# A graph network on one core: the source one-hot built in two buffers, the work of each iteration reordered, and the degrees summed on ScalarE

## The chip, the core and the metric

The kernel runs on one core of a Trainium2 chip. The metric is the device time of one execution in microseconds (us); "before" is the median of three runs, 1054.37 us.

## What is computed

A graph with 3125 nodes of 128 features and 53125 edges (sorted by their target `dst`) with 32 features each. The nodes are normalised, and two message steps follow. In each, every edge joins its source's row, its target's row and its own features, goes through a two-layer perceptron, and the results are summed over the edges of each target:

```python
h = jnp.maximum(_layernorm(x, axis=-1), 0.0)
for _ in range(MESSAGE_STEPS):          # 2
    h_i = h[ei]                         # ei = src
    h_j = h[ej]                         # ej = dst, sorted
    edge_input = jnp.concatenate([h_i, h_j, edge_attr], axis=-1)
    m_ij = jax.nn.relu(edge_input @ We1 + be1) @ We2 + be2
    m = jax.ops.segment_sum(m_ij, ej, num_segments=N)
    h = h + m
out = x + h + bias
```

## The kernel before

**The algebra.** The first layer is linear, so the kernel projects the nodes once: table P holds `h @ We1[0:128]` (for sources), Q `h @ We1[128:256]` (for targets). An edge then needs a row of P, a row of Q and its own 32 features. The second layer is linear too, so the relu'd messages are summed first and multiplied by `We2` per node; the bias `be2` enters times the node's degree, for which each node's edges are counted (in step 0 only, `deg_one`). From step 0 to step 1 the tables are updated with the product of the two layers (`w21`), so `h` itself is never stored.

**The stages.** An opening loads, normalises and projects the nodes. Then come the two message steps of 104 groups of 512 edges each, written as 26 iterations of four groups (u = 0 to 3), the middle ones a hardware loop. In iteration i from LAG = 3 on, one tile of 128 nodes is finished too (table rows of the next step, or rows of the output), 23 in the iterations and the last two behind them.

**A group.** Sync (SP) loads the group's source indices, its targets in a row broadcast over 64 partitions, its edge features and a window of 64 rows of Q. All targets of a group lie within 64 nodes. ScalarE makes the picks in two passes (`build_picks`, L438 and L441): |target − node| and then relu(1 − that), a one-hot of the 64 window nodes against 512 edges. TensorE multiplies picks, features and a row of ones by window, weights and bias (`pre_activation`, L567). The row of P comes in another way: GpSimd gathers 128 rows in one indirect DMA (`windowed_group`, L333), four for a group with u = 0 or 2, three for u = 1 or 3. The fourth of these is fetched by TensorE: P is held in SBUF as three bf16 parts whose sum is fp32, and a one-hot of 3200 nodes against 128 edges, multiplied with it, picks the rows (`fetch_rows`, L577, 25 matmuls of 384 columns). That one-hot, `src_onehot`, is built by VectorE in two halves (`build_src_onehot`, L793), the first for u = 0 or 2, the second for u = 1 or 3, and the fetch follows in halves. TensorE spreads the ids for it over the partitions (`spread_ids`, L585). There is one buffer `src_onehot`, so a half is rebuilt when the fetch of the same half of two groups ago has ended. VectorE joins the three parts (`join_rows`, L800), adds gathered rows and TensorE's product (`add_gathered`, L823), ScalarE applies the relu (`relu_group`, L445), VectorE builds a one-hot of each edge's target within the window (`build_sum_onehot`, L809), TensorE sums the messages over it (`sum_messages`, L597) and VectorE adds the sum to the node's column of `msgT` (`add_messages`, L837). In step 0 four more matmuls with a vector of ones sum the same one-hot to the window's degrees (L603), which VectorE adds to `deg_one` (L835).

**The order.** It is written out by hand on each engine, with semaphores between them. TensorE at place u: the edge matmuls of group u, the fetch's half u, the sum of group u − 2; at u = 3 a node tile's update stands ahead (`update_tiles`, L620 and L621), and the next ids behind the edge matmuls. VectorE at place u works on the join, the add of group u − 1, the one-hot for u + 1 and the messages of u − 3; a finished tile of step 1's table is split into its three parts at u = 3 (`split_tiles`, L773, L775, L777) and the tile is finished at the end of the iteration (`finish_tiles`, L854 and L864). ScalarE at place u makes the picks of u + 2, then the relu of u; at u = 3 it first sends the finished tile (`send_tiles`) and makes its first part (L465). GpSimd's gathers of a group wait for the add of the group four places ago, which empties their buffer. Before all this, in step 0, VectorE splits all of P (`split_first`, seven batches), and adds x and relu(norm) for the output (`keep_residual`, L843).

## Time and profile before

| | us |
|---|---|
| median of three runs (1054.32 to 1054.76) | 1054.37 |
| the profiled execution | 1054.37 |
| its span in the profile | 1052.4 |
| TensorE busy in it | 941.6 (89%) |
| VectorE | 551.5 (52%) |
| ScalarE | 443.4 (42%) |
| GpSimd | 705.3 (67%) |

The span runs from the first to the last instruction; about 2 us of the time lie around it. Busy time counts an engine's instructions, not its waits for semaphores or DMAs. A timeline row gives the start, the length, the engine (PE is TensorE, DVE VectorE, ACT ScalarE, POOL GpSimd), the kernel's line, what is written and read, the number of instructions merged into the row, and in brackets how long the engine was idle before and what ended that. The ends of matmuls are modelled. Neighbouring instructions of an engine may overlap a little, so the distance from start to start is the safer number.

### The profile page before, as it was taken

What the parts mean: (1) busy time and instruction counts of PE and PEld (TensorE: products, weight loads), DVE (VectorE), ACT (ScalarE), POOL (GpSimd) and SP (SyncE); (2) the same over time, 40 slices, a digit from 0 to 9 for tenths busy, and PEclk for the clock granted to TensorE, in tenths of its full rate; (3) what the DMA queues carried; (4) which work ended last, traced back from release to release, by engine and by line L of the source; (5) the groups of instructions that cost most, each with busy time, mean ns of one, the idle gap of its engine ahead of it and who ended that gap; (6) DMA issues with size and microseconds to landing.
All of it is one profiled execution on the core that took longest, in us unless ns stands there. A gap on an engine that the chain in (4) does not pass through costs nothing.

```text
span 1052.4 us, 25792 instructions
## 1 busy us (share of the span) xinstructions
PE 941.6 (89%) x6782; PEld 719.8 (68%) x6782; DVE 551.5 (52%) x1262; ACT 443.4 (42%) x786; POOL 705.3 (67%) x753
## 2 busy tenths in 40 slices
PE   4399999999999999999997998999999999999997
PEld 4277777777777767767674776777777777777775
DVE  6455564565555555556554554555545454555543
ACT  5524443443443443443442443443434444444432
POOL 6547766666666766666642777777777777677771
PEclk9699999999999999999996999999999999999998
DMA  6433433343333433433331434444434444444430
GB/s 177 108 79 105 108 99 100 103 104 96 104 102 97 104 101 100 103 98 103 104 83 46 104 105 107 113 108 111 109 103 108 107 108 106 104 101 110 107 98 23
DMA packets 118421, 106.63 MB, mean 101 GB/s; under 512 B 53623, under 2 KB 86781, under 8 KB 118397
## 3 DMA queue, kind: packets, MB, share of 16 engines
q1 hardware_dynamic: 82492, 52.75, 18.7%
q0 software_dynamic: 23296, 47.76, 18.1%
q10 hardware_dynamic: 12608, 5.84, 1.9%
q8 instruction: 11, 0.18, 0.1%
q14 instruction: 14, 0.11, 0.0%
HBM read 98.04 MB, written 8.19 MB: 101 GB/s over the span
## 4 chain that ended last, share of the span: by engine, by line
PE 59%; DVE 13%; issue 10%; DVEq 6%; ACT 4%; DMA 3%; ACTq 2%; POOL 2%; POOLq 0%; SPq 0%
PE bank L577 33%; PE bank L567 10%; PE bank L597 9%; DVE src_onehot L793 6%; DVEq L828 4%; DVE gath L800 3%; DMA gath<-p_tab,src_idx 2%; POOL gath L333 2%; PE bank L620 2%; PE bank L621 2%; ACT lhs L438 1%; ACT lhs L441 1%; PE bank L603 1%; PE bank L522 1%; DMA src_idx<-src_groups 1%
## 5 line engine op out<-in xcount | busy, mean ns | idle before, releaser
L333 POOL DMA_INDIRECT gath<-p_tab,src_idx x728 | 689.1, 947 | 319.9 <-issue 210.1
L577 PE MATMUL bank<-p_parts,src_onehot 128*128 128x384 bf16 x2600 | 461.6, 328 | 59.6 <-DVE src_onehot L793 53.7
L577 PEld LDWEIGHTS bank<-p_parts,src_onehot 128*128 128x128 bf16 x2600 | 245.1, 98 | 224.4 <-issue 75.1
L445 ACT ACTIVATE act_in<-act_in 128x512 f32<-128x512 f32 x208 | 130.3, 626 | 454.1 <-DVE act_in L823 450.1
L800 DVE TENSOR_REDUCE gath<-bank 128x128 f32<-128x384 f32 x104 | 58.0, 557 | 417.9 <-PE bank L577 380.8
L567 PE MATMUL bank<-rhs,lhs 97*128 97x128 f32 x1664 | 238.5, 287 | 20.6 <-DVE p_parts L777 12.1
L567 PEld LDWEIGHTS bank<-rhs,lhs 97*128 97x128 f32 x1664 | 203.0, 192 | 38.3 <-ACT lhs L441 18.5
L597 PEld LDWEIGHTS bank<-onehot,act_in 128*128 128x128 f32 x1664 | 214.2, 193 | 18.3 <-issue 2.6
L597 PE MATMUL bank<-onehot,act_in 128*128 128x64 f32 x1664 | 210.2, 270 | 4.7 <-issue 2.4
L793 DVE TENSOR_TENSOR src_onehot<-bank,node_ids 128x1536 bf16<-128x1536 bf16 x208 | 203.2, 978 | 0.0
L438 ACT ACTIVATE lhs<-dst_rows,window_neg 64x512 f32<-64x512 int32 x208 | 147.2, 708 | 34.9 <-DVE tile_out L864 34.9
L823 DVE TENSOR_TENSOR act_in<-bank,gath 128x512 f32<-128x512 f32 x208 | 142.5, 685 | 31.8 <-DVE gath L800 15.2
L441 ACT ACTIVATE lhs<-lhs 64x512 f32<-64x512 f32 x208 | 131.0, 630 | 6.6
L809 DVE TENSOR_TENSOR onehot<-rel,bank 128x256 f32<-128x256 f32 x208 | 84.7, 408 | 3.0 <-issue 3.0
L837 DVE TENSOR_TENSOR msgT<-msgT,bank 128x64 f32 x208 | 42.9, 206 | 2.9 <-PE bank L597 2.6
L603 PE MATMUL bank<-onehot,ones 128*1 128x64 bf16 x416 | 29.1, 191 | 0.0
L465 ACT ACTIVATE p_parts<-tile_out 128x128 f32 (+1 forms) x23 | 7.1, 310 | 50.4 <-issue 47.2
L451 ACT ACTIVATE deg_tile<-deg_one 2x128 f32 (+1 forms) x46 | 14.2, 308 | 30.1 <-DVE msgT L837 29.6
L835 DVE TENSOR_TENSOR deg_one<-deg_one,bank 1x64 f32 x104 | 20.8, 200 | 3.2 <-PE bank L603 3.2
L603 PEld LDWEIGHTS bank<-onehot,ones 128*1 128x1 bf16 x416 | 15.1, 82 | 7.0
L585 PE MATMUL bank<-ident,fetch_ids 128*128 128x128 bf16 x106 | 15.0, 222 | 1.5 <-ACT bank L428 1.5
L620 PE MATMUL bank<-w,msg_tile 128*128 128x256 f32 x46 | 16.1, 431 | 0.0
(83 smaller groups left out, 259.1 us busy)
## 6 DMA issues: line engine op xcount, KB each, us to landing
dst_rows<-dst_row SPq DMA_DIRECT2D x208, 128.0 KB
lhs<-edge_t SPq DMA_DIRECT2D x208, 64.0 KB
gath<-p_tab,src_idx POOLq DMA_INDIRECT x728
rhs<-q_tab SPq DMA_DIRECT2D x208, 32.0 KB
src_idx<-src_groups SPq DMA_DIRECT2D x208, 2.0 KB
p_tab<-base_tab SPq DMA_DIRECT2D x6, 256.0 KB, 2.2
q_tab<-base_tab SPq DMA_DIRECT2D x6, 256.0 KB, 3.2
p_tab<-tile_out ACTq DMA_DIRECT2D x23, 64.0 KB
```

What stands on the lines that cost most here:

```text
L333: nc.gpsimd.indirect_dma_start(gath[:, u, j, :], None, p_tab[s], bass.IndirectOffsetOnAxis(ap=src_idx[:, u, j:j + 1], axis=0)).then_inc(ga ...
L438: nc.scalar.activation(picks, dst_rows[:, u, :], ACT.Abs, bias=window_neg[:, bass.ds(k, 1)]).then_inc(dst_far_ready, 1)
L441: nc.scalar.activation(picks, picks, ACT.Relu, bias=1.0, scale=-1.0).then_inc(picks_built, 1)
L445: nc.scalar.activation(act_in[:, u, :, :], act_in[:, u, :, :], ACT.Relu).then_inc(relu_done, 1)
L567: last = nc.tensor.matmul(bank[PRE_BANK[u]][:, j * C:(j + 1) * C], lhs[:, u, j * P:(j + 1) * P], rhs[:, u, :], start=True, stop=True)
L577: last = nc.tensor.matmul(fetched, src_onehot[:, t, :], p_parts[s][:, t, :, :].rearrange("p k c -> p (k c)"), start=(t == 0), stop=(t == N ...
L597: last = nc.tensor.matmul(m[:, 0:WINDOW], act_in[:, u, j, :], onehot[:, u, j, :], start=(j == 0), stop=(j == TILES - 1))
L603: last = nc.tensor.matmul(m[0:1, WINDOW:2 * WINDOW], ones[:, :].bitcast(bf16)[:, 1:2], half, start=(j == 0), stop=(j == TILES - 1))
L793: nc.vector.tensor_tensor(src_onehot[:, t0:t1, :], src_ids[u // SPREAD].unsqueeze(1).to_broadcast([P, t1 - t0, P]), node_ids[:, t0:t1, :]. ...
L800: nc.vector.tensor_reduce(gath[:, PE_GROUPS[f], TILES - 1, :], fetched.rearrange("p (k c) -> p c k", k=PARTS), AX.X, ALU.add).then_inc(row ...
L809: nc.vector.tensor_tensor(onehot[:, u, :, :], rel[:, bass.ds(k, 1), :].rearrange("p g j -> p (g j)").unsqueeze(2) .to_broadcast([P, TILES, ...
L823: nc.vector.tensor_tensor(act_in[:, u, :, :].rearrange("p j c -> p (j c)"), bank[PRE_BANK[u]][:, :], gath[:, u, :, :].rearrange("p j c -> ...
```

## The change

1. The source one-hot gets a second buffer: u = 0 and 1 use `src_onehot`, u = 2 and 3 a piece of `hT` read as bf16. A half is rebuilt when the fetch of four groups ago has ended.
2. VectorE's order within an iteration changes: at place u it builds the source one-hot of u + 1 first, then the sum one-hot of u, then adds group u − 1, and joins the fetched rows last; at u = 3 the split of a tile and the next iteration's first one-hot follow the join.
3. `accum_out` makes ScalarE's second pick pass also sum each window node's picks over the 512 edges into a column `deg_cols`; in step 0 one fp32 matmul of that column with a 64x64 identity turns it into a row, in place of the four matmuls with ones. The pass waits until that column's last reader has ended.
4. The first iteration fetches nothing: GpSimd gathers four tiles for each of its groups. VectorE's first split runs inside that iteration, and ScalarE's part copies and its setting of `deg_one` follow the picks of the first two groups.
5. The folding of the two layers' weights moves into the opening; `w2` and a column of `be2` are loaded by ScalarE's queue.
6. The edge matmuls alternate between two PSUM banks instead of three. The residual is added per tile, in step 1, ahead of the finished tile.

```diff
-PRE_BANK = [0, 1, 2, 1]
-BANK_LAG = [4, 2, 4, 2]
+PRE_BANK = [0, 1, 0, 1]
+BANK_LAG = 2
+SPLIT_AT = [range(0, 2), range(2, 4), range(4, 6), range(6, 7)]
...
+        src_onehots = [src_onehot[:, :, :],
+                       hT[:, 0:NP // 2].bitcast(bf16).rearrange("p (t e) -> p t e", t=NODE_TILES)]
...
-                for j in range(by_dma[u]):
+                for j in range(TILES if first and s == 0 else by_dma[u]):
...
+            act.dma_start(w2[:, :], we2).then_inc(w2_in, 16)
+            act.dma_start(be2_col[:, :], be2.rearrange("o c -> c o")).then_inc(w2_in, 16)
...
+                if s == 0 and not first:
+                    act.wait_ge(msgs_summed, done - U + 1)
-                nc.scalar.activation(picks, picks, ACT.Relu, bias=1.0, scale=-1.0).then_inc(picks_built, 1)
+                nc.scalar.activation(picks, picks, ACT.Relu, bias=1.0, scale=-1.0,
+                                     accum_out=deg_cols[:, u:u + 1] if s == 0 else None).then_inc(picks_built, 1)
...
                 for u in range(2):
                     build_picks(0, 0, u, True)
+                act.wait_ge(p_staged, len(BATCHES))
+                for t0, n in BATCHES:
+                    part_first(t0, n)
+                set_degrees()
...
                 if s == 0:
-                    for j in range(TILES):
-
-                        half = onehot[:, u, j, :].bitcast(bf16).rearrange("p (n two) -> p n two", two=2)[:, :, 1]
-                        last = nc.tensor.matmul(m[0:1, WINDOW:2 * WINDOW],
-                                                ones[:, :].bitcast(bf16)[:, 1:2], half,
-                                                start=(j == 0), stop=(j == TILES - 1))
+                    last = nc.tensor.matmul(m[0:1, WINDOW:2 * WINDOW], deg_cols[:, u:u + 1], ident[0:WINDOW, 0:WINDOW],
+                                            start=True, stop=True)
...
-            def build_src_onehot(s, i, u, first):
+            def build_src_onehot(s, i, u):
...
-                if u >= SPREAD or not first:
-                    dve.wait_ge(rows_fetched, U * (s * ITERS + i) + u - SPREAD + 1)
+                dve.wait_ge(rows_fetched, U * (s * ITERS + i) + u - U + 1)
...
             def windowed_iteration(s, i, first, tile, first_tile=False, last=False):
+                opening = first and s == 0
                 for u in range(U):
-                    if u < U - 1:
-                        build_sum_onehot(s, i, u, first and s == 0)
-                    if u == U - 1 and tile and not first_tile and s < STEPS - 1:
-                        split_tiles(s, i - LAG - 1)
+                    if u < U - 1 and not opening and not (first and u + 1 < SPREAD):
+                        build_src_onehot(s, i, u + 1)
+                    build_sum_onehot(s, i, u, opening)
+                    if opening:
+                        split_first(SPLIT_AT[u])
                     if u >= 1 or not first:
                         seq = s * GROUPS + i * U + u - 1
                         it = rows_before(s, i + (u >= 1), (u - 1) % U)
-                        if u in PE_GROUPS:
-                            join_rows(s, i, PE_GROUPS.index(u))
-                        add_gathered(s, seq, it, (u - 1) % U, first and s == 0)
-                    elif u in PE_GROUPS:
+                        add_gathered(s, seq, it, (u - 1) % U, opening)
+                    if u in PE_GROUPS and not opening:
                         join_rows(s, i, PE_GROUPS.index(u))
-                    if u < U - 1 and not (first and s > 0 and u + 1 < SPREAD):
-                        build_src_onehot(s, i, u + 1, first and s == 0)
-                    if u == U - 1:
-                        if not last:
-                            build_src_onehot(s, i + 1, 0, False)
-                        else:
-                            dve.wait_ge(src_spread, s * ITERS + i + 2)
-                        build_sum_onehot(s, i, u, first and s == 0)
+                    if u == U - 1 and tile and not first_tile and s < STEPS - 1:
+                        split_tiles(s, i - LAG - 1)
+                    if u == U - 1 and not (last and s == STEPS - 1):
+                        build_src_onehot(s, i + 1, 0)
...
+                dve.wait_ge(deg_ready, 1)
+                dve.wait_ge(msg_zero, 1)
+                dve.wait_ge(q_prod, len(BATCHES))
...
                     add_messages(s, bases[0], (s + 1) * GROUPS - 3, (GROUPS - 3) % U, False)
+                    if s < STEPS - 1:
+                        for u in range(1, SPREAD):
+                            build_src_onehot(s + 1, 0, u)
                     add_gathered(s, s * GROUPS + GROUPS - 1, rows_before(s, ITERS, U - 1), U - 1, False)
```

How the order of instructions moves, at the three places that matter. On VectorE, at u = 3 of step 0's loop. Before: the last operation of the split, the join, the add of the group (L823) and the next source one-hot (L793), then the sum one-hot and the messages:

```order
L777 TENSOR_TENSOR p_parts<-rest,p_parts 128x128
L799 REGISTER_ALU
L800 TENSOR_REDUCE gath<-bank 128x128
L802 REGISTER_ALU
L817 REGISTER_ALU
L823 TENSOR_TENSOR act_in<-bank,gath 128x512
L789 REGISTER_ALU
L791 REGISTER_ALU
L793 TENSOR_TENSOR src_onehot<-bank,node_ids 128x1536
L809 ISA
L809 TENSOR_TENSOR onehot<-rel,bank 128x256
```

With the change (the same place in step 0's last iteration, which is written out and so has fewer register rows):

```order
L833 TENSOR_TENSOR onehot<-rel,bank 128x256
L847 TENSOR_TENSOR act_in<-bank,gath 128x512
L824 TENSOR_REDUCE gath<-bank 128x128
L798 TENSOR_TENSOR rest<-tile_out,p_parts 128x128
L800 TENSOR_SCALAR p_parts<-rest 128x128
L802 TENSOR_TENSOR p_parts<-rest,p_parts 128x128
L817 TENSOR_TENSOR src_onehot<-bank,node_ids 128x1536
L852 TENSOR_LOAD base_all
L852 ISA x2
```

The sum one-hot and the add moved ahead of the join (L824), and the split's three operations moved behind it, ahead of the next source one-hot (L817).

On TensorE, at u = 0 and 1 of step 0's first loop (L567 and now L592 the edge matmuls, L577 and L602 the fetch, L597 and L622 the sum). Before:

```order
L567 MATMUL bank<-rhs,lhs 128x128 x4
L575 REGISTER_ALU
L577 MATMUL bank<-p_parts,src_onehot 128x384 x12
L591 REGISTER_ALU
L597 MATMUL bank<-onehot,act_in 128x64 x4
L603 MATMUL bank<-onehot,ones 1x64 x4
```

With the change:

```order
L592 MATMUL bank<-rhs,lhs 128x128 x4
L600 REGISTER_ALU
L602 MATMUL bank<-p_parts,src_onehot 128x384 x12
L619 REGISTER_ALU
L622 MATMUL bank<-onehot,act_in 128x64 x4
L625 MATMUL bank<-ident,deg_cols 1x64
```

Only the degrees' four matmuls became one; the order stayed.

On ScalarE, behind the staging of the tables in the opening. Before:

```order
L371 ACTIVATE base_tab<-bank 128x128
L413 ACTIVATE deg_one<-iota_part 2x3200
L416 ACTIVATE w2T<-bank 128x128
L418 ACTIVATE tail_rows<-tail_rows 1x128
L420 ACTIVATE w<-bank 128x256
L421 ACTIVATE be<-bank 1x256
L426 ACTIVATE ident<-ident 128x128
L427 ACTIVATE fetch_ids<-fetch_src 128x54
L428 ACTIVATE bank<-window_ids 128x64
```

With the change:

```order
L441 ACTIVATE lhs<-dst_rows,window_neg 64x512
L446 ACTIVATE lhs,deg_cols<-lhs 64x512
L441 ACTIVATE lhs<-dst_rows,window_neg 64x512
L446 ACTIVATE lhs,deg_cols<-lhs 64x512
L383 ACTIVATE p_parts<-base_tab 128x4x128 x6
L383 ACTIVATE p_parts<-base_tab 128x128
L430 ACTIVATE deg_one<-iota_part 2x3200
L502 ACTIVATE ident<-ident 128x128
L503 ACTIVATE fetch_ids<-fetch_src 128x54
```

The setting of `deg_one`, and the part copies that stood between the staging copies, moved behind the picks of two groups; the weights' copies left this place.

## Rows read from the trace of the kernel before

**Rows 1.** TensorE's timeline in an iteration of step 0 (columns as told above).

```profile
402.68 1.16 PE L567 MATMUL bank<-rhs,lhs 97*128 97x128 f32 x8 [0.37 <-ACT lhs L441]
403.67 2.28 PE L577 MATMUL bank<-p_parts,src_onehot 128*128 128x384 bf16 x13
...
416.02 1.00 PE L597 MATMUL bank<-onehot,act_in 128*128 128x64 f32 x8
416.95 0.28 PE L603 MATMUL bank<-onehot,ones 128*1 128x64 bf16 x4
417.16 1.16 PE L567 MATMUL bank<-rhs,lhs 97*128 97x128 f32 x8
418.69 2.12 PE L577 MATMUL bank<-p_parts,src_onehot 128*128 128x384 bf16 x12 [0.37 <-DVE src_onehot L793]
...
422.23 0.49 PE L567 MATMUL bank<-rhs,lhs 97*128 97x128 f32 x2 [0.38 <-ACT lhs L441]
```

**Rows 2.** VectorE's timeline in the same iteration.

```profile
410.62 0.27 DVE L773 TENSOR_TENSOR rest<-tile_out,p_parts 128x128 f32<-128x128 f32 x1
...
411.43 0.29 DVE L777 TENSOR_TENSOR p_parts<-rest,p_parts 128x128 f32 x1
416.22 0.56 DVE L800 TENSOR_REDUCE gath<-bank 128x128 f32<-128x384 f32 x1 [4.50 <-PE bank L577]
417.00 0.69 DVE L823 TENSOR_TENSOR act_in<-bank,gath 128x512 f32<-128x512 f32 x1 [0.22 <-DVE gath L800]
417.61 0.94 DVE L793 TENSOR_TENSOR src_onehot<-bank,node_ids 128x1536 bf16<-128x1536 bf16 x1
...
419.06 0.41 DVE L854 TENSOR_TENSOR tile_out<-bank,base_tab 128x256 f32<-128x256 f32 x1
```

**Rows 3.** GpSimd's timeline in step 1: its first, two later, its last.

```profile
569.03 1.04 POOL L333 DMA_INDIRECT gath<-p_tab,src_idx  x1 [24.81 <-DMA p_tab<-tail_out]
...
896.39 0.94 POOL L333 DMA_INDIRECT gath<-p_tab,src_idx  x1 [0.90 <-DVE act_in L823]
...
914.50 0.95 POOL L333 DMA_INDIRECT gath<-p_tab,src_idx  x1 [0.92 <-DVE act_in L823]
...
1030.60 0.94 POOL L333 DMA_INDIRECT gath<-p_tab,src_idx  x1 [0.30 <-issue]
```

**Rows 4.** TensorE's timeline in step 1, the fetch at u = 0.

```profile
896.56 2.12 PE L577 MATMUL bank<-p_parts,src_onehot 128*128 128x384 bf16 x12 [0.72 <-DVE src_onehot L793]
```

**Rows 5.** GpSimd's timeline in step 0, a gather beside the split of a tile.

```profile
410.83 0.95 POOL L333 DMA_INDIRECT gath<-p_tab,src_idx  x1 [0.30 <-issue]
```

**Rows 6.** Groups by line: count, then busy us, mean ns, idle before.

```profile
L441 ACT ACTIVATE lhs<-lhs 64x512 f32<-64x512 f32 x208 | 131.0, 630 | 6.6
...
L809 DVE TENSOR_TENSOR onehot<-rel,bank 128x256 f32<-128x256 f32 x208 | 84.7, 408 | 3.0 <-issue 3.0
...
L377 ACT ACTIVATE p_parts<-base_tab 128x512 bf16<-128x512 f32 (+1 forms) x7 | 4.0, 579 | 0.0
```

**Rows 7.** Timelines of the opening, of four engines.

```profile
32.90 2.85 ACT L413 ACTIVATE deg_one<-iota_part 2x3200 f32<-2x3200 f32 x1
...
39.28 0.69 DVE L773 TENSOR_TENSOR rest<-base_tab,p_parts 128x512 f32<-128x512 f32 x1 [14.23 <-ACT bank L428]
...
39.60 1.19 POOL L333 DMA_INDIRECT gath<-p_tab,src_idx  x1 [0.30 <-issue]
...
52.00 0.95 DVE L793 TENSOR_TENSOR src_onehot<-bank,node_ids 128x1536 bf16<-128x1536 bf16 x1
...
71.05 2.12 PE L577 MATMUL bank<-p_parts,src_onehot 128*128 128x384 bf16 x12 [0.19 <-DVE src_onehot L793]
```

**Rows 8.** Busy time by stretch: PE, PEld, DVE, ACT, POOL, PEclk, DMA share, GB/s.

```profile
40.00:60.00 20.00, 7.89 (x44) 5.75 (x44) 16.84 (x25) 3.07 (x5) 3.84 (x4) 0.61 0.17 44
```

**Rows 9.** The chain of waits: from a gather's issue to its landing.

```profile
585.38 3.41 DMA gath<-p_tab,src_idx
```

**Rows 10.** VectorE's timeline, the last group's add.

```profile
1041.16 0.69 DVE L823 TENSOR_TENSOR act_in<-bank,gath 128x512 f32<-128x512 f32 x1
```

More of the change, by code:

```diff
@@ L208, in rows_before @@
         def rows_before(s, i, u):
-            return by_dma[u] * (s * ITERS + i)
+            first = s == 0 and isinstance(i, int) and i == 0
+            return by_dma[u] * (s * ITERS + i) + (0 if first else TILES - by_dma[u])
         def outside_flag(eng):
@@ L563, in pre_activation @@
                 pe.wait_ge(picks_built, done + 1)
[L564 to L565 removed]
+                if not first or u >= BANK_LAG:
+                    pe.wait_ge(sum_done, done - BANK_LAG + 1)
                 for j in range(TILES):
@@ L636, in windowed_iteration @@
                         spread_ids(i + 1)
-                    if not (first and s > 0 and u < SPREAD):
-                        fetch_rows(s, i, u, first)
+                    if not first or (s > 0 and u >= SPREAD):
+                        fetch_rows(s, i, u)
                     if u >= 2 or not first:
@@ L979, in _ @@
                 dve.wait_ge(msg_zero, 1)
-                keep_residual()
+                dve.wait_ge(pool_norm_done, sum(dve_share(n) < n for _, n in BATCHES))
+                keep_residual(0, NODE_TILES, x_sb[:, :, :])
                 dve.wait_ge(residual_kept, 1)
```

131 lines of the change are left out of this document (69 added, 62 removed).

## The prediction, made before the changed kernel had run

> **What bounds the kernel now.** I read the page's counts first, then the groups by line, then the timelines of one steady iteration in either message step, then the two ends of the program. TensorE is busy for 89% of the span and GpSimd, which gathers, for 67% (the table above), so both have to be followed. An iteration is four groups of 512 edges, and in step 0 it lasts 422.23 − 402.68 = 19.55 us [rows 1]. In it TensorE stands still four times: twice about 0.37 us until VectorE has built the source one-hot (the row at 418.69), twice about as long until ScalarE has the picks (402.68, 422.23). The true gaps are a little larger than the rows' idle, as a matmul's end is modelled: unhindered, the fetch follows 0.99 us after the start of the edge matmuls (402.68 to 403.67), at 418.69 it follows after 1.53, so that wait is worth 0.54.
>
> The loop that sets the 19.55 runs like this. At 416.02 (call it T) the fetch that completes a row ends. VectorE joins the rows, adds a group, builds the next one-hot, adds up and finishes a tile at T + 3.04 [rows 2]; ScalarE is released by that, sends the tile, makes its picks, and TensorE goes on at T + 6.21 [rows 1]. From there to the next T are 19.55 − 6.21 = 13.34 us of TensorE's own work with one more one-hot wait in it.
>
> Step 1 has an iteration of 914.50 − 896.39 = 18.11 us [rows 3]. TensorE waits there 0.72 us for a one-hot, twice in an iteration [rows 4], so it has some 16.6 us of work. GpSimd issues a gather every 0.95 + 0.30 = 1.25 us [rows 5], and 14 of them in an iteration: 17.5 us. GpSimd waits only 0.90 − 0.30 us in step 1's iteration [rows 3]. So step 1 has 0.6 us to give per iteration and no more: **the gathers are the next bound**. They go from 569.03 to 1030.60 + 0.94 = 1031.54 [rows 3], 462.5 us, and 364 gathers at 1.25 are 455.2.
>
> **The change, part by part.** The sum is made against the profiled execution, 1054.37 us with a span of 1052.4, which is also the median of the three runs.
>
> *Two one-hot buffers and the new order, step 0.* The wait at the third fetch of an iteration goes, since that one-hot is now built ahead of the join, in the other buffer: −0.53. The one-hot for the next iteration is still built behind the join, and by the new order the tile's split stands between them, where the add of the group stood. The add took 0.61 from start to start (417.00 to 417.61), the split 1.10 (410.62 to 411.43, and 0.29) [rows 2]. So this one-hot comes 0.49 later. VectorE finishes the tile only 0.16 later, as the sum one-hot of 0.33 no longer stands ahead of it. ScalarE, released by that, lets TensorE go on at T + 6.37.
>
> *Degrees by ScalarE and one matmul.* On TensorE four bf16 matmuls of 0.21 us in all (416.95 to 417.16 [rows 1]) become one fp32 matmul of the same 64 columns, in two passes. Bounds from the rows: as fast as two of the four, 0.11, or as slow as two passes of the message sum, a quarter of 0.93 (416.02 to 416.95), 0.23. I take 0.15, so −0.06 a group, −0.12 in the stretch of the loop behind T + 6.37. On ScalarE the second pick pass (0.63 us [rows 6]) also adds up along its row. No row shows what that costs: from nothing, as the pass reads the same elements, to another small ScalarE instruction, 0.29. I take 0.15, and it lies on the path to TensorE: T + 6.52. The pass now also waits for the sum of four groups ago, and behind it on ScalarE stands the relu of two groups ago; that sum has ended by T + 1.1, long before the picks that matter, so I cost it at nothing. Step 0's iteration: 6.52 + 13.34 − 0.53 − 0.12 = 19.2, against 19.55: −0.34, for 22 iterations with a split **−7.5**. The three without it (one of them with a tile) lose both one-hot waits and fall to TensorE's own 16.6 to 18: **−2.8**. The gathers, at 17.5, bound neither.
>
> *The opening.* Before, VectorE splits seven batches from 39.28 to 52.00, only then does TensorE begin, and iteration 1's first fetch stands at 71.05 [rows 7]. Now the first iteration fetches nothing and gathers 16 tiles. But VectorE may not start before the degrees are set. ScalarE has staged everything at 32.90 [rows 7]; two more DMA issues and three small copies ahead of that make it 33.9. Then come two groups' picks (4 passes, 2.6), the seven part copies (7 × 0.58 less their overlaps, 3.6 [rows 6]) and the 2.85 of the degrees' row: 43.0. VectorE then needs 12.7 for the split, 1.5 for four sum one-hots (0.41 each less overlap) and 1.9 for three adds [rows 2, 6], 59.1. TensorE's fourth edge matmuls wait for the second add, then follow the next ids, a sum and iteration 1's first matmuls, at the lower clock (0.61 of the full one was granted from 40 to 60 [rows 8]): fetch at about 64.5, **−6.5**. At full clock it would be −8.5; if ScalarE's chain is later by 3 us, −3.5. The fold of the weights, moved into the opening, adds about 1 us of TensorE in waits and is in the 33.9.
>
> *Between the steps.* The last group's add comes behind the split and a one-hot of step 1 (1.10 and 0.95), partly hidden by the picks ScalarE makes first: **+1.0**. What VectorE saves later there lies beside the first gathers.
>
> *Step 1.* TensorE needs about 16.6, VectorE and ScalarE less, so gathers run without a pause: 462.5 − 455.2 = **−7.3**. And the end moves up behind them. Before, the kernel ends 1052.4 − 1031.5 = 20.9 after the last gather's issue, because TensorE is two groups behind. Now the last add waits only for its gather: a gather has landed 3.4 us after its issue began [rows 9], 2.5 after its end, and from that add to the end are 1052.4 − 1041.16 = 11.2 [rows 10]. So 13.7: **−7.2**. The residual add, taken apart into one of 128x128 per tile, costs VectorE 0.3 an iteration, which has 7 us free.
>
> That last piece meets a rule. A gather takes 0.95 at 410.83 [rows 5], while VectorE runs the split's subtraction, two SBUF operands of 128x128 at 410.62 [rows 2]; but at 39.60, beside the subtraction and conversion of 128x512, one takes 1.19 [rows 7]. The Trainium skill (GPSIMD Engine Reference, Key points) says that GpSimd shares its SBUF interfaces with VectorE, with contention for instructions in a 2-port mode or with two SBUF inputs. By it the residual adds would slow gathers exactly where they are the bound; the small case in steady state does not bear it out, the big one does.
>
> Sum: −6.5 − 2.8 − 7.5 + 1.0 − 7.3 − 7.2 = −30.3, so **1024 us**. The smallest change that a measurement of this kernel can tell is about 0.2%, 2 us.
>
> **Rivals.** *A, step 0 also comes down to the gathers' pace.* If the split's 1.10 hides (the one-hot would have to be ready near T + 2.1) and ScalarE follows, iterations are 17.6, another 1.6 × 22 = −35: 989. For it: there is TensorE time of only 17.8 in it. Against: VectorE's order is fixed, the split stands ahead. 7%.
>
> *B, step 0 gains nothing.* If the summing pass costs 0.29 and the fp32 matmul 0.23, and the one-hot delay reaches the next iteration's picks, iterations stay at 19.5 or go up to 19.8, +7.5 to +14 on the forecast: 1031 to 1038. For it: the one-hot really comes later, and ScalarE's chain is the tail of the loop. 17%.
>
> *C, gathers slowed in step 1.* 23 residual adds, each lengthening one gather by 1.19 − 0.95 = 0.24: +5.5, 1030. 6%.
>
> *D, slower: ScalarE's summing pass.* It stands in every group ahead of TensorE's picks and on the path through T + 6.5. Gains outside step 0's loop are 22.8 us (all terms but the −7.5), so it decides from an iteration of 19.55 + 22.8 / 22 = 20.6, that is from a pass of 0.63 + 1.5 = 2.2 us instead of my 0.78. At 3 us each iteration is 21.4 and the time 1073. For it: no row shows such a pass. Against: the elements are the same 512. 3%.
>
> *E, the second buffer does nothing*, since VectorE is in order and its one-hots stay behind the joins. Then the −0.53 goes, and with it 12 us in step 0, and TensorE in step 1 keeps 17.4, still inside the gathers: 1036. The order of instructions speaks against it for every second one-hot. 4%.
>
> **How the numbers follow.** The forecast's own case has 63% and reaches, by its bounds (opening ±3, pass and matmul −4 to +5, step 1's tail ±3), from 1014 to 1033. The range takes in B, C and E and leaves out A and D: 1008 to 1038. Everything but D and a slice of B is faster: 0.95; within 0.2%: 0.02; slower 0.03.
>
> **What would show it.** In the new profile: step 1's gathers 1.25 apart with no wait for VectorE, and about 455 us from first to last; the end 14 us behind the last; step 0's iteration near 19.2, with TensorE waiting about 1 us for the one-hot behind the split and none at the third fetch; ScalarE's second pass near 0.78; the degree matmul near 0.15; iteration 1's first fetch near 64.5. The prediction is wrong if step 0's iteration lies below 18.5 or above 19.6, if gathers in step 1 pause, or if the summing pass is over 1 us.

## The result, and the profile after

The changed kernel takes **1039.72 us**, median of 4 runs (1037.08 to 1042.08), beside 1054.51 us for the kernel before on the same chip: a ratio of 0.9859, 95% interval 0.9835 to 0.9883. That is faster by 15 us (1.4%), half of the 30 that were forecast, and just outside the range. The profiled execution took 1039.71 us with a span of 1037.9.

The counts of the page, of the changed kernel:

```profile
PE 943.1 (91%) x6522; PEld 717.8 (69%) x6522; DVE 568.5 (55%) x1279; ACT 447.8 (43%) x890; POOL 706.7 (68%) x755
...
PEclk9779999999999999999997899999999999999998
```

I cut the execution at four places that both traces have, to see where the time lies. First the opening's end, step 0's last fetch and step 1's first and last gather, in the timelines of TensorE and GpSimd:

```profile
62.84 2.82 PE L602 MATMUL bank<-p_parts,src_onehot 128*128 128x384 bf16 x12
...
550.74 2.27 PE L602 MATMUL bank<-p_parts,hT 128*128 128x384 bf16 x13
```

```profile
569.94 0.94 POOL L339 DMA_INDIRECT gath<-p_tab,src_idx  x1 [27.41 <-DMA p_tab<-tail_out]
...
1023.27 0.94 POOL L339 DMA_INDIRECT gath<-p_tab,src_idx  x1 [0.30 <-issue]
```

In the kernel before, step 0's last fetch began at 550.54, and the other places are in [rows 3, 7]. The pieces:

| piece (us) | before | after | change | predicted |
|---|---|---|---|---|
| to iteration 1's first fetch | 71.05 | 62.84 | −8.2 | −6.5 |
| from there to step 0's last fetch | 479.5 | 487.9 | **+8.4** | **−10.3** |
| to step 1's first gather | 18.5 | 19.2 | +0.7 | +1.0 |
| step 1's gathers, with the last | 462.5 | 454.3 | −8.2 | −7.3 |
| from there to the end | 20.9 | 13.7 | −7.2 | −7.2 |

Four pieces came as forecast, within 1.7 us. Step 0's loop did not: it became slower, and the 18.7 us between +8.4 and −10.3 are more than the whole miss of 15.8 us between the two sums (−14.5 measured, −30.3 forecast). Of the 18.7, 0.7 lie in the three iterations without a split (125.36 − 71.05 = 54.3 us before, 115.04 − 62.84 = 52.2 now, −2.1 for a forecast of −2.8), and 18.0 in the 22 with one.

**What its iteration does now.** TensorE's timeline in an undisturbed iteration (T, the end of the fetch that completes a row, is 409.75):

```profile
409.75 1.00 PE L622 MATMUL bank<-onehot,act_in 128*128 128x64 f32 x8
410.68 0.27 PE L625 MATMUL bank<-ident,deg_cols 64*1 64x64 f32 x2
410.88 1.16 PE L592 MATMUL bank<-rhs,lhs 97*128 97x128 f32 x8
413.15 2.12 PE L602 MATMUL bank<-p_parts,src_onehot 128*128 128x384 bf16 x12 [1.11 <-DVE src_onehot L817]
...
416.72 1.16 PE L592 MATMUL bank<-rhs,lhs 97*128 97x128 f32 x8 [0.41 <-ACT lhs L446]
```

VectorE's in the same stretch:

```profile
409.95 0.56 DVE L824 TENSOR_REDUCE gath<-bank 128x128 f32<-128x384 f32 x1 [4.81 <-PE bank L602]
410.85 0.29 DVE L798 TENSOR_TENSOR rest<-tile_out,p_parts 128x128 f32<-128x128 f32 x1 [0.34 <-DVE gath L824]
411.29 0.35 DVE L800 TENSOR_SCALAR p_parts<-rest 128x128 f32 x1 [0.15 <-DVE rest L798]
411.79 0.29 DVE L802 TENSOR_TENSOR p_parts<-rest,p_parts 128x128 f32 x1
412.00 0.95 DVE L817 TENSOR_TENSOR src_onehot<-bank,node_ids 128x1536 bf16<-128x1536 bf16 x1
412.90 0.21 DVE L859 TENSOR_TENSOR deg_one<-deg_one,bank 1x64 f32 x1
413.04 0.20 DVE L861 TENSOR_TENSOR msgT<-msgT,bank 128x64 f32 x1
413.41 0.42 DVE L877 TENSOR_TENSOR tile_out<-bank,base_tab 128x256 f32<-128x256 f32 x1 [0.17 <-issue]
```

Read them together. Before, TensorE stood still in three pieces of 0.36 to 0.38 us: two for a one-hot (at 408.45 and 418.69) and one for the picks (402.68 and 422.23 in [rows 1] are the same place, one iteration apart). The row at 408.45, and the windows of one iteration before and of one now (TensorE's busy time comes first behind the length):

```profile
408.45 2.12 PE L577 MATMUL bank<-p_parts,src_onehot 128*128 128x384 bf16 x12 [0.36 <-DVE src_onehot L793]
```

```profile
402.68:422.23 19.55, 18.44 (x136) 13.80 (x136) 10.68 (x26) 8.19 (x16) 13.24 (x14) 1.00 0.39 101
```

```profile
393.45:413.15 19.70, 18.25 (x129) 13.57 (x129) 10.95 (x27) 8.24 (x19) 13.26 (x14) 1.00 0.41 100
```

That is 1.11 us of idle time in three pieces before, and some 1.5 in two now, of 1.11 and 0.41. The first piece is the wait for the one-hot behind the split, which is begun at T + 2.25 where it was at T + 1.59 [rows 2]. VectorE begins to finish the tile at T + 3.66, where it did at T + 3.04, and TensorE goes on at T + 6.97, where it was at T + 6.21 [rows 1].

**And the clock falls behind it.** In five of the 22 iterations with a split the granted clock falls: four of them take 20.8 us from first fetch to first fetch, the others 19.1 to 20.1, and the fifth is step 0's last, where TensorE also waits 1.32 us for VectorE's add at 538.43, a wait that the iterations before it do not have (what causes it is open). This is the wait in one of the four, and then the windows of the iteration before it, of that one, and of most of step 0's loop (busy time of each engine, then the granted clock, the DMA share, GB/s):

```profile
272.64 3.71 PE L602 MATMUL bank<-p_parts,src_onehot 128*128 128x384 bf16 x12 [1.20 <-DVE src_onehot L817]
```

```profile
252.70:272.40 19.70, 18.24 (x128) 13.56 (x128) 10.95 (x27) 8.24 (x19) 13.28 (x14) 1.00 0.40 100
272.40:293.30 20.90, 19.75 (x128) 14.10 (x128) 10.99 (x28) 8.24 (x19) 13.90 (x15) 0.92 0.39 97
...
80.00:535.00 455.00, 425.31 (x2952) 314.58 (x2951) 250.76 (x594) 187.75 (x432) 307.46 (x325) 0.98 0.40 100
```

The twelve matmuls take 3.71 us instead of 2.12, as most of them run at the lower of the two levels, 1.2 GHz, before 2.4 comes back. In the kernel before, the same 455 us were granted the full clock throughout:

```profile
80.00:535.00 455.00, 430.76 (x3188) 323.23 (x3189) 247.00 (x599) 190.34 (x346) 310.91 (x329) 1.00 0.39 102
```

### The profile page after: what moved, and what is told of

Its sections match the earlier page's. It is cut to its first block, busy times and chain, and to the rows that moved or that the text cites. A ratio compares the mean times of both kernels' runs of the same rounds, so it can differ in the third digit from the quotient of the medians.

```text
span 1037.9 us, 25463 instructions
## 1 busy us (share of the span) xinstructions
PE 943.1 (91%) x6522; PEld 717.8 (69%) x6522; DVE 568.5 (55%) x1279; ACT 447.8 (43%) x890; POOL 706.7 (68%) x755
## 3 DMA queue, kind: packets, MB, share of 16 engines
q1 hardware_dynamic: 82204, 52.68, 19.1%
## 4 chain that ended last, share of the span: by engine, by line
PE 41%; DMA 23%; issue 10%; DVE 8%; POOL 8%; ACT 4%; DVEq 3%; ACTq 2%; SPq 1%; POOLq 0%
PE bank L602 19%; DMA gath<-p_tab,src_idx 17%; PE bank L592 10%; POOL gath L339 8%; DMA src_idx<-src_groups 6%; PE bank L622 6%; PE bank L641 2%; PE bank L642 2%; DVEq L852 1%; DVE gath L824 1%; DVE act_in L847 1%; PE bank L625 1%; ACT lhs L441 1%; DVE rest L798 1%; DVE p_parts L800 1%
## 5 line engine op out<-in xcount | busy, mean ns | idle before, releaser
L592 PE MATMUL bank<-rhs,lhs 97*128 97x128 f32 x1664 | 243.4, 291 | 32.7 <-DVE act_in L847 13.1
L602 PE MATMUL bank<-p_parts,src_onehot 128*128 128x384 bf16 x1275 | 235.6, 337 | 29.5 <-DVE src_onehot L817 23.6
L592 PEld LDWEIGHTS bank<-rhs,lhs 97*128 97x128 f32 x1664 | 206.9, 195 | 57.6 <-ACT lhs L446 18.8
L622 PEld LDWEIGHTS bank<-onehot,act_in 128*128 128x128 f32 x1664 | 216.3, 194 | 18.6 <-issue 5.7
L602 PE MATMUL bank<-p_parts,hT 128*128 128x384 bf16 x1275 | 224.7, 327 | 0.0
L622 PE MATMUL bank<-onehot,act_in 128*128 128x64 f32 x1664 | 212.0, 271 | 4.6 <-DVE msgT L861 2.7
L602 PEld LDWEIGHTS bank<-p_parts,src_onehot 128*128 128x128 bf16 x1275 | 124.5, 101 | 115.9 <-issue 44.8
L824 DVE TENSOR_REDUCE gath<-bank 128x128 f32<-128x384 f32 x102 | 56.8, 557 | 226.2 <-PE bank L602 224.2
L602 PEld LDWEIGHTS bank<-p_parts,hT 128*128 128x128 bf16 x1275 | 122.8, 98 | 70.6 <-issue 0.7
L446 ACT ACTIVATE lhs<-lhs 64x512 f32<-64x512 f32 x208 | 131.0, 630 | 60.3 <-PE bank L625 54.8
L817 DVE TENSOR_TENSOR src_onehot<-bank,node_ids 128x1536 bf16<-128x1536 bf16 x102 | 100.9, 989 | 14.1 <-DVE gath L824 4.6
L817 DVE TENSOR_TENSOR hT<-bank,node_ids 128x1536 bf16<-128x1536 bf16 x102 | 99.8, 978 | 0.0
L625 PE MATMUL bank<-ident,deg_cols 64*1 64x64 f32 x208 | 28.4, 216 | 0.0
L446 ACT ACTIVATION_READ_ACCUMULATOR lhs<-lhs 64x1 f32 x104 | 19.4, 187 | 0.0
```

What stands on the lines that cost most here:

```text
L446: nc.scalar.activation(picks, picks, ACT.Relu, bias=1.0, scale=-1.0, accum_out=deg_cols[:, u:u + 1] if s == 0 else None).then_inc(picks_bu ...
L592: last = nc.tensor.matmul(bank[PRE_BANK[u]][:, j * C:(j + 1) * C], lhs[:, u, j * P:(j + 1) * P], rhs[:, u, :], start=True, stop=True)
L602: last = nc.tensor.matmul(fetched, src_onehots[u // SPREAD][:, t, :], p_parts[s][:, t, :, :].rearrange("p k c -> p (k c)"), start=(t == 0) ...
L622: last = nc.tensor.matmul(m[:, 0:WINDOW], act_in[:, u, j, :], onehot[:, u, j, :], start=(j == 0), stop=(j == TILES - 1))
L817: nc.vector.tensor_tensor(src_onehots[u // SPREAD][:, t0:t1, :], src_ids[u // SPREAD].unsqueeze(1).to_broadcast([P, t1 - t0, P]), node_ids ...
L824: nc.vector.tensor_reduce(gath[:, PE_GROUPS[f], TILES - 1, :], fetched.rearrange("p (k c) -> p c k", k=PARTS), AX.X, ALU.add).then_inc(row ...
```

## The experiments

The theory after the comparison, S: VectorE's order sets step 0's loop. The split stands between the join and the one-hot that TensorE waits for, which makes one long wait where there were short ones, and the clock falls behind it. The rivals: the new degrees cost the time (D), the second buffer brings nothing or everything (B), the start is still late (the opening's wait for `deg_one`). The letters in the expectations below are their own and not those of the prediction's rivals. Ratios are against the runs of the kernel before on the same chip (1055.78, 1055.27 and 1054.87 us in the three batches).

**The split ahead of the join.** One block of VectorE's program moved up:

```diff
+                    if u == U - 1 and tile and not first_tile and s < STEPS - 1:
+                        split_tiles(s, i - LAG - 1)
                     if u in PE_GROUPS and not opening:
                         join_rows(s, i, PE_GROUPS.index(u))
-                    if u == U - 1 and tile and not first_tile and s < STEPS - 1:
-                        split_tiles(s, i - LAG - 1)
                     if u == U - 1 and not (last and s == STEPS - 1):
                         build_src_onehot(s, i + 1, 0)
```

> The changed kernel with one move: at u = 3 the tile's split stands ahead of the join, where VectorE waits 4.8 us for the fetch anyway, instead of behind it. Theory S (the split in front of the next one-hot is what keeps step 0 slow, and the 1.1 us that TensorE then waits is also what lets its clock fall): the wait at the fetch of u = 0 shrinks from 1.11 us to under 0.2, step 0's iteration falls from 19.75 to about 18.6, and no stretch of half clock is left in step 0's loop; total about 1039.7 - 22 x 1.1 - 6 = 1010. Rival A (ScalarE's chain through the finished tile and the picks sets the loop whatever the one-hot does): TensorE goes on with the second group's edge matmuls as late as now, iterations stay above 19.4, total above 1032. Rival C (TensorE's own work is the bound): above 1030 too, with the wait moved elsewhere.

Measured: **1011.77 us** (1009.34 to 1012.87), ratio 0.9575 (0.9546 to 0.9604). The split now lies in VectorE's own idle time (before the join it still waits 3.78 us for TensorE), and the one-hot comes right behind the join:

```profile
407.14 0.27 DVE L798 TENSOR_TENSOR rest<-tile_out,p_parts 128x128 f32<-128x128 f32 x1
...
412.02 0.56 DVE L824 TENSOR_REDUCE gath<-bank 128x128 f32<-128x384 f32 x1 [3.78 <-PE bank L602]
412.79 0.96 DVE L817 TENSOR_TENSOR src_onehot<-bank,node_ids 128x1536 bf16<-128x1536 bf16 x1 [0.21 <-DVE gath L824]
```

TensorE's wait for it is all but gone (1.13 us from the edge matmuls to the fetch at 414.08, 0.99 if nothing hinders), the one for ScalarE's picks stays (0.49), and from 80 to 480 us the granted clock is full:

```profile
414.08 2.12 PE L602 MATMUL bank<-p_parts,src_onehot 128*128 128x384 bf16 x12
...
417.73 1.16 PE L592 MATMUL bank<-rhs,lhs 97*128 97x128 f32 x8 [0.49 <-ACT lhs L446]
```

```profile
80.00:480.00 400.00, 391.03 (x2769) 292.92 (x2768) 235.11 (x557) 177.17 (x406) 286.63 (x303) 1.00 0.42 107
```

S is confirmed: this move is worth 28 us. From iteration 5's first fetch to iteration 25's the trace has 507.11 − 134.54 = 372.6 us, 18.63 for each of 20 iterations. Against the changed kernel's 19.76 at full clock (worked out below) that is 1.13 us, 25 in 22 iterations; most of the rest is the clock.

**A single one-hot buffer**, in the new order:

```diff
-        src_onehots = [src_onehot[:, :, :],
-                       hT[:, 0:NP // 2].bitcast(bf16).rearrange("p (t e) -> p t e", t=NODE_TILES)]
+        src_onehots = [src_onehot[:, :, :], src_onehot[:, :, :]]
...
-                dve.wait_ge(rows_fetched, U * (s * ITERS + i) + u - U + 1)
+                dve.wait_ge(rows_fetched, U * (s * ITERS + i) + u - SPREAD + 1)
```

> The changed kernel with a single source one-hot buffer, each half waiting for the fetch of two groups ago as in the kernel before; the new order stays. Theory O (the order removes the wait at the third fetch, the second buffer does nothing): the same time as the changed kernel, 1037 to 1042, the same iteration of 19.75 in step 0 and 17.5 in step 1. Rival B (the second buffer is what removes it): the one-hot for u = 2 comes later, a wait of 0.3 to 0.9 us returns at its fetch, step 0 is longer by 22 x 0.5 = 11 us, so about 1050, or step 1 leaves the gathers' pace.

Measured: 1044.45 us (1042.84 to 1045.89), ratio 0.9886 (0.9859 to 0.9913). Its third fetch waits for nothing either (`src_onehot` at 405.16, without a wait), so it is the order, not the buffer, that removed that wait. Yet it is 4.7 us slower, and its trace has nine iterations in which the clock falls instead of five. Whether the buffer or the clock makes the 4.7 stayed open until the last pair of runs.

**The old degrees**: four bf16 matmuls over the message one-hot, and no sum in the pick pass.

```diff
-                if s == 0 and not first:
-                    act.wait_ge(msgs_summed, done - U + 1)
-                nc.scalar.activation(picks, picks, ACT.Relu, bias=1.0, scale=-1.0,
-                                     accum_out=deg_cols[:, u:u + 1] if s == 0 else None).then_inc(picks_built, 1)
+                nc.scalar.activation(picks, picks, ACT.Relu, bias=1.0, scale=-1.0).then_inc(picks_built, 1)
```

> The changed kernel with the degrees as in the kernel before: four bf16 matmuls with ones, no summing in ScalarE's pass and no wait for TensorE in it. Theory D (the new way of summing buys nothing: TensorE's one fp32 matmul takes the 0.20 us that the four took, and ScalarE pays 0.1 us on the path): iterations of step 0 shorter by about 0.1 us, total 1037 or the same as the changed kernel within its spread (1035 to 1041). Rival E (the degree matmul's single form saves TensorE time): longer by 0.06 x 4 x 26 = 6 us or more, 1046. Rival F (the new wait in ScalarE's pass holds the loop): shorter by over 0.3 us an iteration, under 1032.

Measured: 1037.33 us (1036.52 to 1039.05), ratio 0.9828 (0.98 to 0.9855). The interval overlaps the changed kernel's, so the new degrees, as written, bring nothing. Nor do the 2.4 us show much of a cost: from iteration 5's first fetch to iteration 25's the undisturbed iterations take 19.73 us on average, beside 19.79 in the changed kernel, and the clock falls in three iterations instead of five, which alone is about 2 us. The page of the changed kernel shows both halves of that. The fp32 matmul takes 0.20 us from start to start (410.68 to 410.88 above), as the four bf16 ones did (0.21 [rows 1]); and the summing pass has the old duration, but a second instruction of 0.19 us behind it. The groups by line, of the changed kernel:

```profile
L446 ACT ACTIVATE lhs<-lhs 64x512 f32<-64x512 f32 x208 | 131.0, 630 | 60.3 <-PE bank L625 54.8
...
L446 ACT ACTIVATION_READ_ACCUMULATOR lhs<-lhs 64x1 f32 x104 | 19.4, 187 | 0.0
```

The 54.8 us that ScalarE stands at L446 are the added wait for TensorE's degree matmul of four groups ago. They lie beside TensorE's work: where TensorE waits for picks, ScalarE goes from one pass to the other without a gap, as before.

**The degree matmul in bf16.** A window's degree is a count from 0 to 512, and the upper half of the fp32 word is read as bf16, as the old code did with its one-hot. An odd count above 256 has more binary digits than bf16 holds and would lose the last.

```diff
-                    last = nc.tensor.matmul(m[0:1, WINDOW:2 * WINDOW], deg_cols[:, u:u + 1], ident[0:WINDOW, 0:WINDOW],
+                    last = nc.tensor.matmul(m[0:1, WINDOW:2 * WINDOW], deg_cols[:, u:u + 1].bitcast(bf16)[:, 1:2], ident16[0:WINDOW, 0:WINDOW],
```

> The changed kernel with only the degree matmul in bf16. Theory S: of the four matmuls in an iteration, the ones behind the fetches of u = 0, 1 and 2 are in TensorE's own stretch or ahead of the wait for picks, the one behind the fetch of u = 3 stands ahead of the wait for the one-hot and gives nothing: about 2 x 0.13 us of 19.75 an iteration, total 1039.7 - 6 = 1034. Rival E (the summing by the fp32 matmul costs what was gained everywhere): 1039.7 - 104 x 0.13 = 1026.

Measured: 1033.65 us (1031.37 to 1037.13), ratio 0.9799 (0.977 to 0.9827). The matmul takes 0.12 us from start to start instead of 0.20:

```profile
398.58 0.19 PE L625 MATMUL bank<-ident,deg_cols 64*1 64x64 bf16 x1
398.70 1.16 PE L592 MATMUL bank<-rhs,lhs 97*128 97x128 f32 x8
```

(rows of the combined kernel below). So the type is worth 6 us: the undisturbed iteration is 19.50 us instead of 19.76, 5.7 us in 22 iterations, as theory S had it. Against the old four matmuls, 1037.33 us, one matmul in bf16 is 3.7 us faster, but those two intervals overlap.

**ScalarE's picks ahead of the tile's sending**, at the last group of an iteration:

```diff
-                    if u == U - 1 and tile:
-                        send_tiles(s, i - LAG, split=True)
                     if u == U - 2 and tile:
...
                         build_picks(s + 1, 0, u + 2 - U, False)
+                    if u == U - 1 and tile:
+                        send_tiles(s, i - LAG, split=True)
                     relu_group(s, i, u)
```

> The changed kernel with ScalarE's order at u = 3 changed: the picks for the second group first, then the sending of the finished tile, then the relu. Theory S says that two waits bound the loop, and this takes only the second: TensorE's second edge matmuls no longer wait for ScalarE (0.41 us by the idle in the row, some 0.5 from start to start), the one-hot's 1.1 us stays; iteration 19.75 - 0.5 = 19.25, total 1039.7 - 22 x 0.5 = 1029. Rival A (ScalarE's chain alone sets the loop): 19.75 - 1.5 or less, total under 1012. A rival without effect (VectorE's add of the fourth group takes its place): 1037 to 1042.

Measured: 1027.94 us (1026.89 to 1029.11), ratio 0.9736 (0.9709 to 0.9762), where 1029 was expected. The wait for the picks is gone, and that for the one-hot, 0.93 to 1.18 us, stays:

```profile
406.84 2.12 PE L602 MATMUL bank<-p_parts,src_onehot 128*128 128x384 bf16 x12 [1.13 <-DVE src_onehot L817]
```

The two waits are separate, each with its own cure. This version also shows that one piece is not three: TensorE's idle time in an iteration is about the 1.1 us of the kernel before, but in one piece, and in three iterations the clock still falls, where with three pieces it never did.

**VectorE waits for `deg_one` only where it first adds to it**:

```diff
+                        if opening:
+                            dve.wait_ge(deg_ready, 1)
                         add_messages(s, window_base(k), s * GROUPS + k, (u - 3) % U, opening and u == 3)
...
-                dve.wait_ge(deg_ready, 1)
```

> The changed kernel, but VectorE waits for the degrees' row to be set only ahead of its first addition to it, not before its first instruction. Theory: in the opening the chain is ScalarE's part copies and the row of the degrees, 2.85 us, ahead of VectorE's split; now the split begins with the first part copy, about 6 us earlier (37 instead of 43), and iteration 1's first fetch at 57 to 59 instead of 63; total 1039.7 - 5 = 1034 to 1036. Rival G (something else takes the place: window loads of table Q, gathers of the first groups): the first fetch at 62 or later, total within the changed kernel's 1037 to 1042.

Measured: 1033.99 us (1033.07 to 1034.56), ratio 0.9795 (0.9778 to 0.9811). VectorE starts to split at 37.19 instead of 43.31, and iteration 1's first fetch begins at 56.81 instead of 62.84: 6.0 us, and the time is 5.7 shorter. The rival, that something else would take the place, did not come.

**The three together, then with the bf16 degree matmul.** The edits are those shown.

> Three moves together: split ahead of the join, ScalarE's picks ahead of the sending of the tile, and the late wait for the degrees. Theory S: neither wait is left in step 0, so an iteration is TensorE's own work, 18.6 - 0.5 - 0.1 = 18.0 us, just above the gathers' 17.5; total 1011.8 - 22 x 0.6 - 5 = 993. Rival H (the gains overlap: the same chain through VectorE's finishing of the tile is paid only once, so picks first gives nothing on top): 1006. Rival A' (gathers already hold step 0 at 17.5 plus waits for the buffers): no shorter than 1000.

> The same three moves, and the degree matmul in bf16: the upper halves of the fp32 column (counts, exact) against the bf16 identity, one pass instead of two. Theory: with both waits gone TensorE's own work is step 0's bound, so what the degree matmul saves counts in full until the gathers' 17.5 us is reached: 0.20 us becomes about 0.07, 4 x 0.13 = 0.5 us per iteration, 25 iterations: 12 us less than the three moves alone, about 981. Rival A' (gathers are the bound of step 0 by then): the same time as the three moves alone within 2 us.

Measured: **992.23 us** (992.09 to 993.71), ratio 0.9406 (0.9389 to 0.9422), as expected (993), and **985.37 us** (982.53 to 986.7), ratio 0.9328 (0.9307 to 0.9349), where 981 was expected: the degree matmul gives back 0.08 us, not 0.13. The second is the fastest here, 6.7% below the kernel before. From 80 to 480 us its TensorE is busy all the time, and GpSimd has 14 gathers in an iteration with nothing between them but its own 0.30:

```profile
80.00:480.00 400.00, 400.00 (x2811) 306.63 (x2809) 244.56 (x582) 191.17 (x428) 302.94 (x319) 1.00 0.44 112
```

```profile
402.63 1.13 POOL L339 DMA_INDIRECT gath<-p_tab,src_idx  x1 [0.30 <-issue]
404.06 0.95 POOL L339 DMA_INDIRECT gath<-p_tab,src_idx  x1 [0.31 <-issue]
...
420.33 1.12 POOL L339 DMA_INDIRECT gath<-p_tab,src_idx  x1 [0.30 <-issue]
```

An iteration lasts 420.33 − 402.63 = 17.70 us, against 18.00 to 18.19 in the version with the fp32 matmul (four gains of 0.08 are 0.32): neither engine shows a wait, and step 0 too is at the gathers' pace. Only in its last iteration, behind a wait of 1.57 us for VectorE's add, does the clock fall once. That is rival A's state (it put an iteration at 17.6), reached by orders that the change does not have.

**Work in the wait.** The last question is whether the clock falls because TensorE stands still. Six matmuls of the fetch's shape, whose product the fetch overwrites, stand where TensorE waited 1.1 us:

```diff
+                if u == 0 and s == 0:
+                    for t in range(6):
+                        nc.tensor.matmul(fetched, ident16[:, :], p_parts[s][:, t, :, :].rearrange("p k c -> p (k c)"),
+                                         start=True, stop=True)
+                pe.wait_ge(src_onehot_ready, U * (s * ITERS + i) + u + 1)
```

The last line stood at the head of the block and is moved behind the new ones.

> The changed kernel, and in step 0 six extra fetch matmuls (384 columns, about 0.17 us each, 1.0 us in all) that TensorE does while it would wait 1.1 us for the first fetch's one-hot; their product is overwritten by the fetch. Theory K (the five half-clock stretches in step 0 follow from TensorE standing still there): undisturbed iterations stay at 19.7 to 19.8, the half-clock stretches in step 0's loop go, and with them 5 to 6 us: 1033 to 1035. Rival (the stretches have another cause): as many of them, and the time stays within 2 us of the changed kernel's 1039.7. Second rival: the extra matmuls push the fetch back by more than they fill, iterations get 0.1 to 0.3 longer and the time is 1036 or more although the stretches are gone.

> The same extra matmuls in the version with a single source one-hot buffer, which took 1044.5 us with nine half-clock stretches in step 0's loop. If the second buffer is worth nothing in itself and the 4.7 us between that version and the changed kernel were clock alone: the same time as the kernel with the extra matmuls and two buffers, within 2 us (1032 to 1036). If the buffer is worth something in itself: 2 to 5 us slower than that one.

Measured: 1040.71 us (1040.18 to 1041.95), ratio 0.9868 (0.9852 to 0.9885), with two buffers, and 1039.87 us (1038.09 to 1041.62), ratio 0.9863 (0.9846 to 0.9879), with one. The time is that of both rivals, not of K; the trace tells them apart. TensorE's timeline and windows of the first:

```profile
412.53 1.16 PE L592 MATMUL bank<-rhs,lhs 97*128 97x128 f32 x8
413.53 1.14 PE L602 MATMUL bank<-p_parts,ident 128*128 128x384 bf16 x6
414.64 2.12 PE L606 MATMUL bank<-p_parts,src_onehot 128*128 128x384 bf16 x12
```

```profile
80.00:535.00 455.00, 443.58 (x3108) 325.84 (x3108) 251.66 (x594) 188.08 (x432) 307.76 (x326) 1.00 0.39 100
```

From iteration 5's first fetch to iteration 25's, the changed kernel takes 533.96 − 134.13 = 399.8 us and this one 533.16 − 138.01 = 395.2, at the full clock: 4.7 us for the four iterations there in which the clock fell, as K had it. But the extra matmuls also stand in iterations 1 to 4, most of which had no wait to fill, and put iteration 5's fetch at 138.01 instead of 134.13. Most of the gain went there, and the stretch behind the last gather, which differs from trace to trace (below), took the rest. The fifth fall stays with two buffers, as no filler stands in the wait ahead of it; behind the same wait, with one buffer, there is none:

```profile
537.72 1.13 PE L592 MATMUL bank<-rhs,lhs 97*128 97x128 f32 x8 [1.40 <-DVE act_in L851]
538.69 3.96 PE L606 MATMUL bank<-p_parts,src_onehot 128*128 128x384 bf16 x13
```

```profile
538.04 1.13 PE L591 MATMUL bank<-rhs,lhs 97*128 97x128 f32 x8 [1.40 <-DVE act_in L850]
539.00 2.28 PE L605 MATMUL bank<-p_parts,src_onehot 128*128 128x384 bf16 x13
```

That TensorE's standing still makes the clock fall is shown by this, for this loop: four falls became none, and with one buffer nine became none. All executions agree, not only the profiled ones: the mean granted clock was 0.962 to 0.966 of the full one without the extra matmuls and 0.968 to 0.973 with them, and with one buffer 0.954 to 0.963 and 0.966 to 0.970. Which of the long waits is followed by a fall is open: those at 213.31 and 393.45 in the changed kernel were as long (1.20 and 1.19) as the four that were. That filling the wait pays is not shown. And the pair settles the buffer (the times are within 0.9 us of each other, as expected of a buffer without worth, though not at the 1032 to 1036 us named there): between the same fetches the single buffer took 404.6 us without the extra matmuls and 394.8 with them, 9.8 less, for eight of the nine iterations in which the clock fell. At full clock an iteration is 19.74 us with one buffer and 19.76 with two. **The second buffer is worth nothing in itself**, in this order of VectorE's work. Why the clock fell nine times without it and five with it is not settled.

## Why the prediction was right and where it was wrong

**Right, with the size:** the opening (VectorE starts at 42.97, forecast 43.0, and reaches the source one-hot at 59.08, forecast 59.1; only the stretch from there to the fetch was put 1.7 us too long), the step between the steps (+0.7 for +1.0), and step 1 at the gathers' pace without a pause (454.3 us, forecast 455.2). The tail of 13.7 us came to the tenth, which is in part luck: the ten other versions above, whose code there is the same or nearly so, have 13.9 to 15.8. Rival C, gathers slowed by the residual adds, did not come: step 1's gathers stand 1.24 to 1.28 apart to the end, but for one at 1.34. But the reason I gave against the rule behind it was too easy. In the fastest version a gather that begins with the split's subtraction of 128x128 takes 1.13 us (402.63 above), others 0.95. At 410.83 in the kernel before [rows 5] the gather met only the subtraction's last 0.06 us. The Trainium skill (GPSIMD Engine Reference, Key points) names contention with VectorE for two SBUF inputs, and the row at 402.63 agrees with it in the small case too. In these traces it goes by whether the two meet at the gather's start. The residual adds have two SBUF inputs as well, and in step 1 of the changed kernel 19 of them ran beside a gather that had begun 0.11 us or more earlier; all 19 gathers took 0.94 to 0.95. Three were running as a gather began, and those took 0.98, 0.98 and 1.03. One of each kind:

```profile
887.13 0.94 POOL L339 DMA_INDIRECT gath<-p_tab,src_idx  x1 [0.30 <-issue]
...
887.24 0.29 DVE L866 SCALAR_TENSOR_TENSOR tile_out<-norm,x_sb 128x128 f32 x1
```

```profile
833.27 0.29 DVE L866 SCALAR_TENSOR_TENSOR tile_out<-norm,x_sb 128x128 f32 x1
...
833.35 1.03 POOL L339 DMA_INDIRECT gath<-p_tab,src_idx  x1 [0.30 <-issue]
```

**Wrong: the step on the iteration of step 0, 19.2 us.** It was 19.76 at full clock, so no gain but a loss of 0.2, and 0.56 more than forecast. Times 22 the 0.56 are 12 us of the 18.0. Its parts, as the prediction put them:

- *The one-hot comes 0.49 later.* It came 0.66 later: the split starts 0.90 behind the join's start, where the add started 0.78 behind it, and takes 1.15 to the one-hot's start instead of 1.10.
- *VectorE finishes the tile only 0.16 later.* 0.62 later. I gave back the 0.33 of the sum one-hot that no longer stands ahead of it, but forgot that the tile's add now follows the two adds at 0.37 us (0.17 of it idle) instead of 0.13, and started from a one-hot that was 0.17 too early. This is the largest part, 0.46 in all.
- *The summing pass costs 0.15.* About right: from the tile to TensorE's next matmul 3.31 us instead of 3.17.
- *The degree matmul gives back 0.06 a group.* Nothing: 0.20 for 0.21.
- *The third fetch's wait goes, −0.53.* It went. But the stretch from T to TensorE's going on, which one chain through VectorE and ScalarE sets, grew from 6.21 to 6.97 us, by 0.76, and that is more.

One reading was wrong too, without bearing on the sum: TensorE stood still three times in an iteration of the kernel before, not four, as 402.68 and 422.23 are one place in two iterations.

Rival B had the later one-hot that reaches the next picks, and 19.5 to 19.8 for the iteration; of its two prices the fp32 matmul's came near (0.20 for 0.23), the pass's did not (0.14 for 0.29). I gave it 17%, and its 1031 to 1038 ended too low since it kept the full clock.

**Missing: the clock.** The prediction summed waits, put TensorE's wait for the one-hot at about 1 us, and asked nothing of the clock behind it. Before, 1.11 us of idle time lay in three pieces; with 1.11 us in one piece the granted clock fell to half in four iterations of the loop, and once more in the last: about 1.2 us each (4.7 for four, 9.8 for eight above), 6 us in all. 12 and 6 are the 18 that were missed, to the accuracy of such a sum: the last iteration's own wait of 1.32 us is in it too.

## What to carry to other kernels

When an instruction block is moved, ask first what stands behind it that another engine waits for. VectorE waited 4.8 us for TensorE just ahead of the join, and the split would have been free there; behind the join it stood on the loop. A swap of two blocks was worth more than the whole change, 28 us against 15. Count the longest single wait of TensorE beside the sum of its waits. And before a computation is moved to save matmuls, price the replacement by its type: here one fp32 matmul cost what four bf16 ones had.

## What the runs showed of the hardware

- ScalarE's activation with a sum along the row keeps its duration (630 ns) but adds an instruction of 187 ns.
- An fp32 matmul of 64 columns takes 0.20 us from start to start, and in bf16 0.12; four bf16 ones in a row took 0.21.
- The granted clock fell to half in four of the 21 iterations before the last that have one wait of 0.9 to 1.2 us and one of about 0.4. In those with three waits of 0.36 to 0.38, or with one of about 0.49 and another of 0.14, it did not fall.
- A gather's issue on GpSimd took 1.11 to 1.14 us in nine of the ten cases of the fastest version (80 to 480 us) in which the split's subtraction of 128x128 began within 0.05 us behind it; in the tenth the gather took 0.94 and the subtraction 0.31 instead of 0.27. Where a residual add, also of two SBUF inputs, began 0.11 us behind it or later, the gather took 0.94 to 0.95.
